# Output bias inside the output projection, and GpSimd's early layer-norm steps ahead of the second RoPE unit

## The chip, the cores and the metric

The program runs on the 8 cores of one Trainium2 chip. Each core holds half a sequence and no core talks to another. The metric is the device time in microseconds (us) of the slowest core. The engines are TensorE (PE, its weight loads PEld), VectorE (DVE), ScalarE (ACT), GpSimd (POOL) and SyncE (SP), which only issues DMAs.

## The reference

For `x` of shape (4, 4096, 1024):

```python
x = x + 0.5 * ffn(layernorm(x))       # r = sigmoid(xr Wr); k = relu(xk Wk)^2; r * (k Wv); xr, xk mix with the token before
x = x + attention(layernorm(x))       # 16 heads of 64, RoPE, window of 128 to both sides; out @ Wo + Wo_bias
x = x + 0.5 * ffn(layernorm(x))       # the same weights
```

In the kernel V's bias isn't added to V. As the softmax sums to one, it is multiplied by Wo once and added to Wo's bias. This joint output bias, 1024 numbers, is what the change is about.

## The kernel before

A core takes 18 token tiles of 128 (two are halo). They go through in pairs `p`. Five in-order instruction streams, one for each engine, meet at semaphores, and PSUM's eight banks are given out by a table that `psum_plan` writes ahead of time: whoever opens a bank waits until its last user has been evacuated.

- **Stage a**, the first FFN, pairs 0 to 8: TensorE does `keys`, `recept`, `values` of a pair. VectorE makes the mixed inputs of the next pair (`mix_d`, `mix_k`, `mix_r`, lines 831 to 852), the statistics of a later one (`stats`, lines 782 to 785) and adds the results (`gates`, lines 864 and 867). GpSimd turns a variance into a scale (`rstd`, lines 272 to 276), ScalarE applies it (line 600), and a DMA transposes the result for `mix_d`. After pair 5 `bias_product` (line 1169) multiplies V's bias, spread over 128 rows in `bvrep`, by Wo. In pair 6 `add_bias` (line 886) adds it to `borep`, which holds Wo's bias in every partition.
- **Attention**, `p` from 0 to 10 with eight steps `s`, one order of (p, s) written out for all engines. A step has on TensorE a unit of projections (Q, K: line 1149; V: line 1141; output projection W of token tile r: line 1159), the scores of one group of four heads (line 1190), and the weighted sum of the group of two steps ago (line 1207). A group goes from the scores to VectorE's row maxima (line 972), ScalarE's exponentials (line 692), VectorE's mask multiplication `window` (line 981, one step later), a DMA transposition of P into PT that SP issues (line 486), the weighted sum, and VectorE's `normalise` (lines 1013 to 1017).
- W of r = 2p - 4 stands at s = 1 and of r = 2p - 3 at s = 5. Its input comes by a DMA transposition (`attn_t`, line 492) that SP issues two steps ahead, behind a PT of that step. The residual is loaded into `xp`, `add_bo` (line 957) adds `borep` to it on VectorE at the end of step 2 (odd r) or 7 (even r), and `add_w` (line 965) adds the two banks of W.
- GpSimd does RoPE for most of Q and K, a unit at a time in three instructions (lines 330, 333, 348): two units K at s = 0, two at s = 2, then four of Q. For r up to 7 (`EARLY`) it also does the third layer norm's `rstd` in between. VectorE's `stats3` (lines 794 to 797) feeds it, ScalarE's `apply3` (line 608) waits for it, and behind `apply3` in ScalarE's order stand the evacuations of V (line 678), whose banks TensorE needs for the V units of s = 4.
- **Stage c**, the second FFN: pairs 1 and 2 between the last attention steps, pairs 3 to 8 alone.

```python
                for key in b_units(p, s):
                    rope(key)
                r = {0: 2 * p - 4, 2: 2 * p - 3}.get(s, 0)
                if 1 <= r <= EARLY:
                    rstd("c", r)
```

Of the kernel before, what the change touches and what calls it, by code (L numbers as in the profile page):

```python
# [18 lines left out]
EARLY = 7  # L19
# [7 lines left out]
def b_units(p, s):  # L27
    if p <= LAST:
        if s in (0, 2, 6, 7):
            kind, u = ("K", s) if s < 4 else ("Q", 2 * (s - 6))  # L30
            return [(kind, p, u), (kind, p, u + 1)]
        if s in (3, 4):
            return [("V", p, s - 3, 0), ("V", p, s - 3, 1)]
    elif s in (0, 2):
        return [("kc", p - 8, s), ("kc", p - 8, s + 1)]
    elif s in (3, 4):
        return [("rc", p - 8, s - 3, 0), ("rc", p - 8, s - 3, 1)]
    elif s in (6, 7):
        return [("vc", p - 8, s - 6, 0), ("vc", p - 8, s - 6, 1)]
    r = 2 * p - 4 if s == 1 else 2 * p - 3  # L40
    return [("W", r, 0), ("W", r, 1)] if 1 <= r <= 17 else []
# [22 lines left out]
def psum_plan():  # L64
    fill, count, turn = {}, [0] * 8, [0]

    def put(key, bank):
        fill[key] = (bank, count[bank])
        count[bank] += 1

    def rotate(key, banks):
        put(key, banks[turn[0] % len(banks)])
        turn[0] += 1

    every, three = list(range(8)), [5, 6, 7]
    u = [ffn_units("a", p) for p in range(LAST + 1)]
    for key in opening():
        rotate(key, every)
    for p in range(3, LAST + 1):
        for k in range(3):  # L80
            for key in u[p][k]:
                rotate(key, every)
        if p == 5:
            for h in range(2):
                rotate(("bo", h), every)
    for p in range(11):
        for s in range(8):
            for key in b_units(p, s):
                rotate(key, every if 8 * p + s < 12 else three)
            if group(p, s):  # L90
                r, g = group(p, s)
                for j in range(4):
                    put(("S", r, g, j), j)
            if 8 * p + s >= 2:
                before = group((8 * p + s - 2) // 8, (8 * p + s - 2) % 8)
                if before:
                    put(("O",) + before, 4)
    for p in range(3, LAST + 1):
        for keys in ffn_units("c", p):
            for key in keys:  # L100
                rotate(key, every)
    return fill
# [13 lines left out]
def build_nc():  # L116
# [56 lines left out]
        bufs["a"][n].append(at(name, shape, F16, off))  # L173
    lnb = at("lnb", [128, 8, 128], F16, C0 + 12544)
    l2_tm = [at(f"l2t{i}", [128, DM], F16, U0 + 78336 + 2 * K * i) for i in range(2)]
    borep = at("borep", [128, DM], F32, U0 + 83456)
    l3_tm = at("l3t", [128, DM], F16, U0 + 81408)

    xp = [at(f"xp{i}", [128, DM], F32, U0 + 4 * K * i) for i in range(2)]
# [15 lines left out]
    mask = at("masks", [128, 3, 256], BF16, K0 + 3072)  # L195
    ident = at("ident_sb", [128, 128], F16, K0 + 4608)
    bvrep = at("bvrep", [128, 8, 128], F16, K0 + 5376)
    mu = at("mu_sb", [128, 16], F32, K0 + 7424)
    qkb = at("qkb_sb", [128, 16], F32, K0 + 7488)
    bn = at("bn", [128, 4, 12], F32, K0 + 7552)  # L200
# [30 lines left out]
    def bank(key):  # L231
        return pb[FILL[key][0]]

    def evac_sem(key):
        return S[f"ev{FILL[key][0]}"]
# [22 lines left out]
    def gpsimd_program(g):  # L258
        def rstd(st, r):
            m = mv[:, r % 4, :]  # L260
            g.wait_ge(S[f"stat_{st}"], nth(st, r))
            norm(m, S[f"rstd_{st}"])
# [90 lines left out]
            rope(key)  # L353
        for p in range(2, LAST + 1):
            for s in (0, 2, 6, 7):
                for key in b_units(p, s):
                    rope(key)
                r = {0: 2 * p - 4, 2: 2 * p - 3}.get(s, 0)
                if 1 <= r <= EARLY:
                    rstd("c", r)  # L360
        for r in range(EARLY + 1, 18):
            rstd("c", r)

# [406 lines left out]
    def vector_program(v):  # L770
# [107 lines left out]
        v.tensor_scalar(qkb[:, 0:8], qkb[:, 0:8], 0.125, None, ALU.mult).then_inc(S["bias"], 1)  # L878
        v.wait_ge(S["dve"], own[0])
        def bias_rows():  # L880
            v.tensor_copy(bvrep[:, :, :], AP(vb, 0, [[8, 128], [1, 8], [0, 128]])).then_inc(S["bias"], 1)

        def add_bias(h):
            v.wait_ge(S["late"], 32)
            v.wait_ge(*full(("bo", h)))
            v.tensor_tensor(borep[:, 512 * h:512 * (h + 1)], bank(("bo", h)), borep[:, 512 * h:512 * (h + 1)],
                            ALU.add).then_inc(evac_sem(("bo", h)), 1)

        mix_d("a", 0)
        mix_k("a", 0)  # L890
# [31 lines left out]
        for p in range(3, LAST + 1):  # L922
            if p > 3:
                gates("a", p - 1, 1)
            if p == 6:
                add_bias(0)
                add_bias(1)
            square("a", p, 0)
            if p < LAST:
                stats("a", 2 * p + 2)  # L930
                stats("a", 2 * p + 3)
            square("a", p, 1)
            stats2(2 * p - 2)
            stats2(2 * p - 1)
            square("a", p, 2)
            square("a", p, 3)
            if p < LAST:
                mix_d("a", p + 1)
                mix_k("a", p + 1)
                mix_r("a", p + 1)  # L940
            gates("a", p, 0)
# [7 lines left out]
        v.wait_ge(S["gcos"], 32)  # L949
        v.tensor_scalar(sinr[:, :, 0, :], sinr[:, :, 1, :], -1.0, None, ALU.mult).then_inc(S["const"], 1)  # L950

        biased = {}

        def add_bo(r):
            x = xp[(r + 1) % 2]
            v.wait_ge(S[f"xl{r % 2}"], 16 * ((r + 1) // 2))
            step(v.tensor_tensor(x[:, :], x[:, :], borep[:, :], ALU.add))
            biased[r] = own[0]

        def add_w(key):  # L960
            _, r, h = key
            x = xp[(r + 1) % 2][:, 512 * h:512 * (h + 1)]
            v.wait_ge(*full(key))
            v.wait_ge(S["dve"], biased[r])
            v.tensor_tensor(x, bank(key)[:, :], x, ALU.add).then_inc(evac_sem(key), 1)

        def maxima(r, g):
# [54 lines left out]
        for p in range(11):  # L1022
            for s in range(8):
                for i, key in enumerate(b_units(p, s)):
                    if key[0] == "W":
                        add_w(key)
                    elif (key[0] == "Q" and p == 0) or (key[0] == "K" and p < 2):
                        rope(key)
                    if i == 0 and ahead:
                        window(*ahead)  # L1030
                        ahead = None
                if ahead:
                    window(*ahead)
                ahead = group(p, s)
                if group(p, s):
                    maxima(*group(p, s))
                before = group((8 * p + s - 2) // 8, (8 * p + s - 2) % 8) if 8 * p + s >= 2 else None
                if before:
                    normalise(*before)
                if s == 2 and 1 <= 2 * p - 3 <= 17:  # L1040
                    add_bo(2 * p - 3)
                if s == 7 and 1 <= 2 * p - 2 <= 17:
                    add_bo(2 * p - 2)
                if s == 1 and 1 <= 2 * p - 4 <= EARLY:
                    stats3(2 * p - 4)
                if s == 5 and 1 <= 2 * p - 3 <= EARLY:
                    stats3(2 * p - 3)
                if (p, s) == (8, 3):
                    mix_d("c", 1)
                if (p, s) == (8, 6):  # L1050
                    mix_k("c", 1)
                if (p, s) == (9, 1):
                    mix_r("c", 1)
                if (p, s) == (9, 3):
                    mix_d("c", 2)
                if (p, s) == (9, 5):
                    mix_k("c", 2)
                if (p, s) in ((9, 6), (9, 7)):
                    gates("c", 1, s - 6)
                if (p, s) == (10, 0):  # L1060
                    mix_r("c", 2)
                if (p, s) == (10, 3):
                    mix_d("c", 3)
                if (p, s) == (10, 4):
                    mix_k("c", 3)
                if (p, s) == (10, 5):
                    mix_r("c", 3)
                if (p, s) == (10, 6):
                    gates("c", 2, 0)
                if (p, s) == (10, 7):  # L1070
                    gates("c", 2, 1)
# [15 lines left out]
    def tensor_program(t):  # L1087
# [65 lines left out]
        def out_proj(key):  # L1153
            _, r, h = key
            if h == 0:
                t.wait_ge(S[f"atf{r % 2}"], 16 * ((r + 1) // 2))
            ps = open_bank(key)
            for c in range(8):
                last = t.matmul(ps[:, :], attn_fm[r % 2][:, c, :], wo[:, c, 512 * h:512 * (h + 1)],  # L1159
                                start=(c == 0), stop=(c == 7))  # L1160
            last.then_inc(S[f"full{FILL[key][0]}"], 1)

        def bias_product(h):
# [96 lines left out]
        for p in range(3, LAST + 1):  # L1260
            ffn_pair("a", p)
            if p == 5:
                bias_product(0)
                bias_product(1)

        for p in range(11):
            for s in range(8):
# [104 lines left out]
```

## Time and profile before

| | us |
|---|---|
| median of the runs | 808.84 (three runs: 808.33, 808.84, 813.05) |
| profiled execution, span of its slowest core (core 5) | 821.9 |
| profiled execution, span of the fastest core (core 0) | 795.2 |
| TensorE busy, core 5 | 719.6 (88%) |
| VectorE busy, core 5 | 607.0 (74%) |
| GpSimd busy, core 5 | 306.8 (37%) |

The span reaches from a core's first instruction to its last. The profiled execution's own time is its slowest core's span, 821.9 us, and what little lies around it, which the profile doesn't show; it was a slower execution than the three that were timed. Attention begins at about 234 us on core 5 and ends at about 673 us, overlapped at its end by stage c.

### The profile page before, as it was taken

To read this page: it belongs to the slowest core of one execution; us is meant where nothing else is said; L and a number is where in the kernel's file an instruction comes from. 1 tells how busy PE (TensorE), PEld (TensorE's weight loads), DVE (VectorE), ACT (ScalarE), POOL (GpSimd) and SP (SyncE) were. 2 spreads that over 40 slices of the span, in tenths; PEclk is the share of its full clock that TensorE was granted. 3 is DMA by queue.
4 is the path that set the end of the run, shared out by engine and by line. 5 is a ranking of instruction groups with operands and counts; after the bars stand their busy time and mean duration, and the time that the engine had idled before them with its cause. 6 is when DMAs were issued, how large, how long until landed. Compare 5 with 4: busy or idle time off the path is not lost.

```text
span 821.9 us, 17729 instructions; the slowest of 8 cores (795.2 to 821.9 us)
## 1 busy us (share of the span) xinstructions
PE 719.6 (88%) x5552; PEld 432.7 (53%) x5552; DVE 607.0 (74%) x1198; ACT 364.6 (44%) x667; POOL 306.8 (37%) x360
## 2 busy tenths in 40 slices
PE   0699999999999779898798888986798899999997
PEld 0474555565566645465455555552543445555553
DVE  2873988889864676879797878885887756678773
ACT  3443244433444755475756656662454223222231
POOL 3410232221110584959695969693700001110000
PEclk9899999999999988999999999997778788889999
DMA  9996489876980677779887888786677744323411
GB/s 183 204 166 101 158 197 189 202 156 126 217 181 14 117 109 132 159 154 156 168 168 156 179 143 160 162 142 116 137 171 167 160 143 147 114 74 122 128 53 77
DMA packets 207498, 119.36 MB, mean 145 GB/s; under 512 B 175152, under 2 KB 190000, under 8 KB 207408
## 3 DMA queue, kind: packets, MB, share of 16 engines
q1 hardware_dynamic: 191392, 103.30, 55.4%
q0 software_dynamic: 16016, 14.94, 13.9%
q8 instruction: 47, 0.77, 0.4%
q14 instruction: 43, 0.35, 0.2%
HBM read 57.40 MB, written 32.77 MB: 110 GB/s over the span
## 4 chain that ended last, share of the span: by engine, by line
PE 50%; DVE 17%; issue 10%; DMA 9%; POOL 7%; ACT 3%; SPq 2%; DVEq 1%; ACTq 0%; POOLq 0%
PE psum L1103 12%; PE psum L1115 10%; PE psum L1127 9%; PE psum L1149 8%; PE psum L1159 5%; DMA PT<-P 5%; PE psum L1141 3%; DVE psum L864 3%; DVE nmx L972 2%; POOL rt L333 2%; DVE P L981 2%; PE psum L1207 2%; PE psum L1190 2%; POOL qT L348 2%; DMA lnfa<-lta 2%
## 5 line engine op out<-in xcount | busy, mean ns | idle before, releaser
L692 ACT ACTIVATE P<-psum,nmx 128x384 bf16<-128x384 f32 x272 | 135.6, 583 | 124.7 <-DVE nmx L972 119.3
L272 POOL TENSOR_SCALAR mv<-mv 128x1 f32<-128x1 f32 x53 | 13.4, 253 | 377.8 <-DVE mv L785 274.4
L972 DVE TENSOR_REDUCE nmx<-psum 128x2 f32<-128x768 f32 x136 | 123.4, 947 | 23.2 <-PE psum L1190 23.0
L330 POOL TENSOR_TENSOR rt<-raw,cosr 128x512 f16<-128x512 f16 x60 | 75.3, 1255 | 70.2 <-ACT raw L665 62.8
L981 DVE TENSOR_TENSOR P<-P,masks 128x1024 bf16<-128x1024 bf16 x68 | 69.8, 1026 | 23.2 <-ACT P L692 22.8
L333 POOL TENSOR_TENSOR rt<-raw,sinr 128x512 f16<-128x512 f16 x60 | 80.2, 1337 | 0.0
L1159 PE MATMUL psum<-wo,atfm 128*128 128x512 f16 x272 | 69.8, 416 | 7.7 <-DMA atfm<-attm 7.5
L1103 PE MATMUL psum<-xkc,wk 128*128 128x256 f16 x512 | 67.9, 301 | 8.6 <-DVE xkc L843 5.6
L1141 PE MATMUL psum<-wqv,l2f 128*128 128x512 f16 x288 | 66.6, 384 | 9.8 <-ACT vaug L678 9.8
L665 ACT ACTIVATE raw<-psum,qkb_sb 128x256 f16<-128x256 f32 (+1 forms) x144 | 59.4, 475 | 30.8 <-PE psum L1149 24.9
L1127 PE MATMUL psum<-wv,kfa 128*128 128x512 f16 x288 | 63.3, 379 | 6.0 <-DVE kfa L857 6.0
L1103 PE MATMUL psum<-xka,wk 128*128 128x256 f16 x576 | 67.7, 281 | 0.2 <-issue 0.2
L1149 PE MATMUL psum<-l2f,wqk 128*128 128x256 f16 x576 | 67.2, 277 | 0.0
L1127 PE MATMUL psum<-wv,kfc 128*128 128x512 f16 x256 | 64.1, 413 | 2.6 <-DVE xc L867 2.6
L1103 PEld LDWEIGHTS psum<-xkc,wk 128*128 128x128 f16 x512 | 54.6, 107 | 21.0 <-issue 9.9
L1149 PE MATMUL psum<-l2f,wqq 128*128 128x256 f16 (+1 forms) x576 | 65.1, 274 | 0.0
L1115 PE MATMUL psum<-wr,xrc 128*128 128x512 f16 x256 | 63.3, 410 | 0.4 <-DVE xrc L852 0.4
L1115 PE MATMUL psum<-wr,xra 128*128 128x512 f16 x288 | 63.5, 379 | 0.0
L1103 PEld LDWEIGHTS psum<-xka,wk 128*128 128x128 f16 x576 | 58.1, 101 | 9.9 <-issue 0.4
L1149 PEld LDWEIGHTS psum<-l2f,wqk 128*128 128x128 f16 x576 | 56.1, 99 | 7.3
L1149 PEld LDWEIGHTS psum<-l2f,wqq 128*128 128x128 f16 x576 | 54.1, 100 | 7.3 <-issue 0.2
L1207 PE MATMUL psum<-vaug,PT 128*128 128x65 f16 x816 | 37.7, 198 | 22.4 <-DMA PT<-P 17.3
(91 smaller groups left out, 1029.3 us busy)
## 6 DMA issues: line engine op xcount, KB each, us to landing
xa<-x SPq DMA_DIRECT2D x18, 512.0 KB, 10.0
x<-xa SPq DMA_DIRECT2D x17, 512.0 KB, 5.4
xp<-x SPq DMA_DIRECT2D x17, 512.0 KB, 4.3
x<-xp SPq DMA_DIRECT2D x17, 512.0 KB, 4.5
xc<-x SPq DMA_DIRECT2D x16, 512.0 KB, 4.6
out<-xc SPq DMA_DIRECT2D x15, 512.0 KB, 2.9
ln<-l2t SPq DMA_DIRECT2D x18, 256.0 KB, 6.4
wk<-wk POOLq DMA_DIRECT2D x4, 512.0 KB, 20.5
```

What stands on the lines that cost most here:

```text
L330: g.tensor_tensor(AP(rt[0], ofs, tok(1)), AP(src, ofs, tok(1)), AP(cosr, 256 * tab + ofs, [[512, 128], [0, 2], [1, 128 * n]]), ALU.mult)
L333: g.tensor_tensor(AP(rt[1], ofs, tok(1)), AP(src, 256 + ofs, [[512, 128], [-256, 2], [1, 128 * n]]), AP(sinr, 512 * tab + ofs, [[1024, 128 ...
L665: last = a.activation(raw[u][:, b, lo:256], bank(key)[:, 256 * b + lo:256 * (b + 1)], AF.Identity, bias=qkb[:, c:c + 1], scale=1.0 if kind ...
L692: a.activation(P[n % 2][:, 384 * j:384 * (j + 1)], pb[j][:, 0:384], AF.Exp, bias=nmx[:, i:i + 1]).then_inc(S[f"ev{j}"], 1)
L972: v.tensor_reduce(nmx[:, 4 * (n % 2) + 2 * b:4 * (n % 2) + 2 * b + 2], AP(psum, 1024 * b, [[4096, 128], [512, 2], [1, 384]]), AX.X, ALU.ma ...
L981: v.tensor_tensor(edges, edges, AP(mask, 256 * kind, [[768, 128], [0, 4], [128, 2], [1, 128]]), ALU.mult).then_inc(S["gated"], 1)
L1103: last = t.matmul(ps[:, 256 * j:256 * (j + 1)], wk[:, c, 128 * (2 * u + j):128 * (2 * u + j + 1)], bufs[st]["xk"][place(st, p)][:, c, :], ...
L1115: last = t.matmul(ps[:, :], bufs[st]["xr"][place(st, p)][:, c, 128 * i:128 * (i + 1)], wr[:, c, 512 * h:512 * (h + 1)], start=(c == 0), st ...
L1127: last = t.matmul(ps[:, :], bufs[st]["kfm"][place(st, p)][:, c, 128 * i:128 * (i + 1)], wv[:, c, 512 * h:512 * (h + 1)], start=(c == 0), s ...
L1141: last = t.matmul(ps[:, :], ln2fm[p % 2][:, c, 128 * u:128 * (u + 1)], wqv[:, c, 512 * key[3]:512 * (key[3] + 1)], start=(c == 0), stop=(c ...
L1149: last = t.matmul(ps[:, 256 * b + lo:256 * (b + 1)], w[:, c, 128 * ch:128 * (ch + 1)], ln2fm[p % 2][:, c, lo:256], start=(c == 0), stop=(c ...
L1159: last = t.matmul(ps[:, :], attn_fm[r % 2][:, c, :], wo[:, c, 512 * h:512 * (h + 1)], start=(c == 0), stop=(c == 7))
```

## The change

The output bias is no longer added on VectorE. `add_bias` now leaves it as two f16 numbers: the rounded value in rows 0 to 63 of a new tile `bo2`, the remainder in rows 64 to 127. The output projection gets a ninth product, a 128 by 128 matrix `share` of 1/64 times `bo2`, into the same bank; `add_bo` is gone. On GpSimd the `rstd` of an even r stands between the two units of s = 0, not behind them; for odd r its place is the same as before.

```diff
         if p == 5:
-            for h in range(2):
+            for h in (1, 0):
                 rotate(("bo", h), every)
...
     def gpsimd_program(g):
...
-                for key in b_units(p, s):
+                for i, key in enumerate(b_units(p, s)):
                     rope(key)
-                r = {0: 2 * p - 4, 2: 2 * p - 3}.get(s, 0)
-                if 1 <= r <= EARLY:
-                    rstd("c", r)
+                    if (s, i) == (0, 0) and 1 <= 2 * p - 4 <= EARLY:
+                        rstd("c", 2 * p - 4)
+                    if (s, i) == (2, 1) and 1 <= 2 * p - 3 <= EARLY:
+                        rstd("c", 2 * p - 3)
...
         def bias_rows():
+            step(v.memset(share[:, :], 1.0 / 64))
...
         def add_bias(h):
             v.wait_ge(S["late"], 32)
             v.wait_ge(*full(("bo", h)))
-            v.tensor_tensor(borep[:, 512 * h:512 * (h + 1)], bank(("bo", h)), borep[:, 512 * h:512 * (h + 1)],
-                            ALU.add).then_inc(evac_sem(("bo", h)), 1)
+            cols = slice(512 * h, 512 * (h + 1))
+            step(v.tensor_tensor(borep[:, cols], bank(("bo", h)), borep[:, cols], ALU.add))
+            v.wait_ge(S["dve"], own[0])
+            step(v.tensor_copy(bo2[:, cols], borep[:, cols]))
+            v.wait_ge(S["dve"], own[0])
+            v.tensor_tensor(bo2[64:128, cols], borep[64:128, cols], bo2[64:128, cols], ALU.subtract
+                            ).then_inc(evac_sem(("bo", h)), 1)
...
             if p == 6:
+                add_bias(1)
                 add_bias(0)
-                add_bias(1)
...
-        def add_bo(r):
-            x = xp[(r + 1) % 2]
-            v.wait_ge(S[f"xl{r % 2}"], 16 * ((r + 1) // 2))
-            step(v.tensor_tensor(x[:, :], x[:, :], borep[:, :], ALU.add))
-            biased[r] = own[0]
...
             v.wait_ge(*full(key))
-            v.wait_ge(S["dve"], biased[r])
+            v.wait_ge(S[f"xl{r % 2}"], 16 * ((r + 1) // 2))
             v.tensor_tensor(x, bank(key)[:, :], x, ALU.add).then_inc(evac_sem(key), 1)
...
-                if s == 2 and 1 <= 2 * p - 3 <= 17:
-                    add_bo(2 * p - 3)
-                if s == 7 and 1 <= 2 * p - 2 <= 17:
-                    add_bo(2 * p - 2)
...
         def out_proj(key):
...
+            if r == 1:
+                t.wait_ge(*emptied(("bo", h)))
             ps = open_bank(key)
             for c in range(8):
-                last = t.matmul(ps[:, :], attn_fm[r % 2][:, c, :], wo[:, c, 512 * h:512 * (h + 1)],
-                                start=(c == 0), stop=(c == 7))
+                t.matmul(ps[:, :], attn_fm[r % 2][:, c, :], wo[:, c, 512 * h:512 * (h + 1)],
+                         start=(c == 0), stop=False)
+            last = t.matmul(ps[:, :], share[:, :], bo2[:, 512 * h:512 * (h + 1)], start=False, stop=True)
...
             if p == 5:
+                bias_product(1)
                 bias_product(0)
-                bias_product(1)
```

The tile `borep` moves in memory by 1 KB, and `bo2` and `share` are new; no load or store is added.

## Rows read from the trace of the kernel before

**Rows 1.** List of cores: span from first to last instruction, mean granted clock.

```profile
core 5: 821.9 us, clock 0.933
...
core 7: 804.4 us, clock 0.937
```

**Rows 2.** Waits of TensorE, core 5: who waited for whom, us, times, longest.

```profile
PE psum L1207 <- DMA PT<-P: 17.3, 19, 1.9
...
PE psum L1141 <- ACT vaug L678: 9.8, 3, 4.0
...
PE psum L1103 <- DVE xc L867: 2.9, 1, 2.9
```

**Rows 3.** Chain that ended last, 160 to 240 us: start, us, what.

```profile
173.69 1.28 DVE borep L886 x2
...
186.58 1.67 DVE xka L840 x8
188.34 1.22 DVE xka L843
...
206.20 7.07 PE psum L1127 x32
```

**Rows 4.** Costliest groups: line, engine, operation, tiles, shapes | busy, mean ns | idle.

```profile
L957 DVE TENSOR_TENSOR xp<-xp,borep 128x1024 f32<-128x1024 f32 x17 | 26.4, 1555 | 0.0
...
L881 DVE CAST bvrep<-vb_sb 128x1024 f16<-128x1024 f32 x1 | 0.7, 685 | 0.0
```

**Rows 5.** Timeline of TensorE at the full clock: start, us, work [idle before <-releaser].

```profile
304.92 0.52 PE L1207 MATMUL psum<-vaug,PT 128*128 128x65 f16 x12 [0.51 <-DMA PT<-P]
...
415.69 3.62 PE L1159 MATMUL psum<-wo,atfm 128*128 128x512 f16 x16
...
430.62 1.89 PE L1141 MATMUL psum<-wqv,l2f 128*128 128x512 f16 x8
435.71 2.74 PE L1141 MATMUL psum<-wqv,l2f 128*128 128x512 f16 x8 [3.20 <-ACT vaug L678]
...
560.48 0.52 PE L1207 MATMUL psum<-vaug,PT 128*128 128x65 f16 x12 [0.52 <-DMA PT<-P]
```

**Rows 6.** Timeline of TensorE at the granted clock of 0.81.

```profile
622.26 4.36 PE L1159 MATMUL psum<-wo,atfm 128*128 128x512 f16 x16 [0.39 <-DMA atfm<-attm]
...
632.85 2.27 PE L1127 MATMUL psum<-wv,kfc 128*128 128x512 f16 x8
```

**Rows 7.** Timeline of the other engines, pair 5, steps 1 to 4.

```profile
424.19 0.21 DVE L797 BATCH_NORM_AGGREGATE mv<-bn 128x2 f32<-128x12 f32 x1
...
426.14 1.15 POOL L348 TENSOR_TENSOR kT<-rt,rt 128x512 f16<-128x512 f16 x1
...
427.51 2.15 DVE L957 TENSOR_TENSOR xp<-xp,borep 128x1024 f32<-128x1024 f32 x1
...
429.59 1.64 DVE L981 TENSOR_TENSOR P<-P,masks 128x1024 bf16<-128x1024 bf16 x1
...
432.32 0.22 POOL L272 TENSOR_SCALAR mv<-mv 128x1 f32<-128x1 f32 x1
...
432.95 1.53 SPq L492 DMA_TRANSPOSE atfm<-attm  x1
...
433.84 1.24 ACT L608 ACTIVATE l3t<-xp,mv 128x1024 f16<-128x1024 f32 x1 [5.90 <-POOL mv L276]
```

**Rows 8.** Timeline of VectorE, pair 9, step 7.

```profile
644.57 1.22 DVE L957 TENSOR_TENSOR xp<-xp,borep 128x1024 f32<-128x1024 f32 x1
```

**Rows 9.** Windows: stretch, length, busy (x) by engine, PEclk, DMA share, GB/s; core 5, core 7.

```profile
300.00:430.00 130.00, 110.36 (x1112) 68.28 (x1108) 107.20 (x181) 76.88 (x159) 96.34 (x86) 0.96 0.83 157
...
300.00:430.00 130.00, 125.92 (x1116) 74.08 (x1115) 107.72 (x182) 77.00 (x159) 97.50 (x87) 0.81 0.81 157
```

**Rows 10.** Waits of TensorE, core 7.

```profile
PE psum L1207 <- DMA PT<-P: 12.5, 15, 2.0
...
PE psum L1141 <- ACT vaug L678: 1.6, 3, 1.1
```

More of the change, by code:

```diff
@@ L175, in build_nc @@
     l2_tm = [at(f"l2t{i}", [128, DM], F16, U0 + 78336 + 2 * K * i) for i in range(2)]
-    borep = at("borep", [128, DM], F32, U0 + 83456)
+    borep = at("borep", [128, DM], F32, U0 + 82432)
+    bo2 = at("bo2", [128, DM], F16, U0 + 85504)
     l3_tm = at("l3t", [128, DM], F16, U0 + 81408)
@@ L197, in build_nc @@
     bvrep = at("bvrep", [128, 8, 128], F16, K0 + 5376)
+    share = at("share", [128, 128], F16, K0 + 8096)
     mu = at("mu_sb", [128, 16], F32, K0 + 7424)
@@ L950, in vector_program @@
         v.tensor_scalar(sinr[:, :, 0, :], sinr[:, :, 1, :], -1.0, None, ALU.mult).then_inc(S["const"], 1)
-        biased = {}
-        def add_bo(r):
-            x = xp[(r + 1) % 2]
-            v.wait_ge(S[f"xl{r % 2}"], 16 * ((r + 1) // 2))
-            step(v.tensor_tensor(x[:, :], x[:, :], borep[:, :], ALU.add))
-            biased[r] = own[0]
         def add_w(key):
```

## The prediction

> **What bounds the kernel now.** I read the list of cores first: core 5 took 821.9 us at a mean granted clock of 0.933, core 7 804.4 us [rows 1]. The reader should keep in mind that cores of one execution differ by more than most edits are worth, so the change is summed on core 5 and checked on core 7. Then the waits of TensorE, since it is the busiest engine (88%): in the attention part it waits 17.3 us in 19 pieces for transposed probabilities (PT) and 9.8 us in three pieces for ScalarE's evacuations of V [rows 2]. VectorE doesn't end most of these waits by name, but it stands in the path of both. Then the chain of waits between 160 and 240 us, because `add_bias` lies there: the two adds of `add_bias` are on the chain, as are the mixing instructions behind them, and the chain changes over to TensorE's `values` only at 206.20 us [rows 3]. So stage a is bound by a loop through VectorE at that place, and attention by TensorE plus waits at the ends of longer loops. The change touches four places, one after the other.
>
> **1. `add_bias`, stage a: +2.6 us.** Before, its two adds take 1.28 us in all [rows 3]. After, each half is an add (0.64), a cast and a subtraction, with a wait of VectorE for itself before each of the last two. A cast of 1024 f32 numbers to f16 took 0.685 us [rows 4], so 512 take about 0.34 by half. The subtraction works on 64 of the partitions and two inputs; I take it like the add, 0.64, since its rows are as long and nothing here shows that fewer partitions take less. Such a wait costs about 0.09: the mixing multiplications end at 188.25 and their successor starts at 188.34 [rows 3]. A half is then 0.64 + 0.09 + 0.34 + 0.09 + 0.64 + 0.09 = 1.89, two are 3.8, less 1.3 is +2.5. Lower bound 1.5 (cast 0.2, subtraction 0.34, half the add), upper bound 3.8 (all three at the add's 0.64 or the cast's full 0.685, with 0.16 for a wait). The memset of `share` is a tenth at most. No cover: these are rows of the chain itself, TensorE's next `keys` wait for this VectorE work, and from 206.20 on TensorE runs without a gap into attention. The other order of the halves is costed at nothing: both banks are filled several microseconds before VectorE comes to them, and the next user of each is eight units later; that cover gone, it would cost one half, 1.9.
>
> **2. The ninth products: +7.7 us.** There are 34 more, 17 tiles by two halves. Sixteen products of 512 columns take 3.62 us and eight 1.89 [rows 5], so one more costs 1.73 / 8 = 0.216. At the granted clock of 0.81 it is (4.36 - 2.27) / 8 = 0.261 [rows 6]. On core 5 tiles 14 to 17 run at 0.81: 26 x 0.216 + 8 x 0.261 = 7.7. The weights of `share` load beside running products as all others do. Bounds: 3.5 if half of them falls into waits that stay, 8.9 if all are at the lower clock. What waits behind: `add_w` needs the full bank, 0.22 later for the first half and 0.43 for the second; step 1's scores and the weighted sum behind it slide by 0.43.
>
> **3. GpSimd's `rstd` ahead of the second K unit: -8.3 us.** It acts three times, for r = 2, 4 and 6; for odd r nothing moves. Take pair 5 [rows 7]: the statistics are ready at 424.40, GpSimd ends the first K unit at 427.29, but comes to `rstd` at 432.32. ScalarE's `apply3` has by then waited 5.90 us and starts at 433.84; behind it stand the evacuations of V, and TensorE waits 3.20 us for a bank [rows 5]. After, `rstd` (1.4 us from 432.32 to 433.7) runs from 427.4 to 428.8 and `apply3` starts 4.9 us earlier, which is more than the wait of 3.20. So the wait goes; all three add up to 9.8 [rows 2]. Late next is W at step 5: its transposition is issued at 432.95, behind the PT transposition that follows the mask multiplication at 429.59, and that multiplication stands directly behind the add of the bias, 427.51 to 429.66 [rows 7]. With that add gone it can start up to 2 us earlier, so the transposition lands some 2.5 us earlier, where TensorE arrives 3.2 earlier or a little more: about 0.5 comes back in each pair, 9.8 - 3 x 0.5 = 8.3. The price on GpSimd: the second K unit ends 1.4 later, but its scores stand at step 5 behind a whole W. Bounds: none (the statistics come too late, below) and 10.7, the 9.8 with the 0.85 that the products behind this wait took more than those ahead of it, 2.74 against 1.89 [rows 5].
>
> **4. The add of the bias gone: -6.0 and -1.2 us.** The 17 adds are 26.4 us of VectorE [rows 4], but that isn't what they are worth. The add stands between `normalise` and the next mask multiplication, on which a PT and TensorE's weighted sum a step later depend. Ten of TensorE's 19 waits for PT lie 6.9 to 9.0 us behind the start of such an add, the first 0.51 at 304.92, the last 0.52 at 560.48 [rows 5], together 7.1 of the 17.3. Each multiplication can start 1.2 to 2.1 us earlier, and no wait of the ten is over 1.4, so they go; as the next transposition can be late too, I credit 6.0. Bounds: 2 (the DMA queue, busy for four fifths of the time [rows 9], sets the landing) and 12 (half of the other nine waits too). In pair 9 the add of 1.22 us stands right ahead of the gating [rows 8] for which TensorE's `keys` wait 2.9 [rows 2]: -1.2.
>
> **The sum.** Core 5: +2.6 + 7.7 - 8.3 - 6.0 - 1.2 = -5.2 us. It is made against the profiled execution, whose own time is at least its span of 821.9 and 13 more than the median of the runs shown, 808.84; I carry the difference over in microseconds. Core 7 had the granted clock of 0.81 from 300 to 430 us, where TensorE was busy for 125.92 of 130 us against core 5's 110.36 [rows 9], so TensorE itself is the bound there. Its waits for V are 1.6 and for PT 12.5 [rows 10]. Twelve products at 0.261 and 22 at 0.216 are 7.9; the same share of PT waits as on core 5 gives 12.5 x 6.0 / 17.3 = 4.3; the sum is +2.6 + 7.9 - 1.6 - 4.3 - 1.2 = +3.4. The metric is the slowest core of a run. I forecast -4: nearly core 5's sum, since cores at the full clock lose the most to waits now, less a little because a run's slowest core may be at 0.81 through a part of attention. That is 805.
>
> **Rivals.**
> - *VectorE's relief reaches further* (faster). If its lateness also makes the other nine PT waits (10.2 us), half of them go, and nothing comes back: +2.6 + 7.7 - 9.8 - 7.1 - 5.1 - 1.2 = -12.9, 796. For it: VectorE is busy for 107 of 130 us [rows 9]. Against: transfers take much of that path.
> - *TensorE at 0.81 is the bound* (slower). Place: pairs 2 to 5; price: 4 x 0.261 = 1.04 a pair with no waits to remove, plus `add_bias`; it decides from the point where the slowest core of a run is one with 0.81 in attention: +3.4, 812. For it: core 7 [rows 9, 10]. Against: the longest span was core 5's, at 0.96 there.
> - *The low clock spreads.* More products leave less idle time, and the granted clock of 0.81 may last longer on the slowest core. A unit of 16 products takes 4.36 instead of 3.62, a fifth more [rows 5, 6]; 60 us more of it in stage c, where nothing waits, cost 60 x 0.17 = 10, so +6 in all, 815. For it: 0.81 did come on core 7 in the densest part. Against: the products add 1% to TensorE's work. The Trainium skill ("TensorE: Matmul & The Clock Gate", Part 1) tells of a limiter that takes a whole die to 13/16 of the clock under dense products of several of its cores. Of the trace, the size agrees (0.81), the whole die doesn't: core 5 stood at 0.96 while core 7 of the same die stood at 0.81 [rows 9].
> - *The moved `rstd` does nothing*, because GpSimd reaches it before the statistics: -5.2 + 8.3 = +3.1, 812. Against: in pair 5 they are 2.9 us early [rows 7].
>
> **Chances.** Forecast 0.50 (its own range 801 to 811), relief reaching further 0.17, TensorE at 0.81 0.18, spreading low clock 0.07, idle `rstd` 0.08. A measurement of this kernel tells about 1%, 8.1 us, from no change. Faster by more than that: most of the second case and the lower edge of the first, 0.21. Slower by more: half of the fourth and the edges of the third and fifth, 0.08. Within 1%: 0.71. The range reaches from the relief's 796 to 814, just short of the spreading clock.
>
> **What would show it.** In the changed profile: VectorE's stretch of `add_bias` of 3.8 us with TensorE's `values` of pair 7 some 2.5 later; 18 products a tile of W taking 4.05 us at the full clock; the three waits for V's evacuations gone, `apply3` of even r waiting under 1.5; the PT waits down from 17.3 to about 11. The prediction is wrong if W's waits for its transposed input grow by more than 1.5 in the sum, if PT waits stay, or if the slowest core's TensorE has no waits left to give.

## The result, and the profile after

The kernel with the change took 801.73 us (median of four runs, 799.72 to 804.22), the kernel before beside it 810.29 (four runs, 808.33 to 813.05). The ratio is 0.9881, with a 95% interval from 0.9851 to 0.9911: 1.2% faster, where 805.0 within 1% was forecast and 796 to 814 given as the range. The profiled execution's longest span is 800.4 us, on core 1.

List of cores after: span, mean granted clock.

```profile
core 1: 800.4 us, clock 0.970
...
core 5: 790.3 us, clock 0.973
...
core 7: 786.1 us, clock 0.977
```

Before, cores 5 and 7 stood at 0.933 and 0.937 [rows 1], with stretches at 0.81. After, no core has such a stretch. So cores are compared below only where both were at full clock or in the short stretches at half of it.

Waits of TensorE after, core 1: who waited for whom, us, times, longest.

```profile
PE psum L1207 <- DMA PT<-P: 24.0, 23, 4.1
...
PE psum L1124 <- DVE kfa L860: 8.0, 5, 2.3
...
PE psum L1158 <- DMA atfm<-attm: 5.6, 10, 1.2
...
PE psum L1100 <- DVE xc L870: 2.4, 2, 1.8
```

The waits for V's evacuation, 9.8 us before, have no line any more. Those for PT didn't shrink, though the prediction put them at about 11: 17.3 us [rows 2] became 24.0. The wait behind pair 9's gating went from 2.9 to 1.8, the longer of the two pieces of the last line.

Timeline of VectorE after, `add_bias`: start, us, work.

```profile
172.54 0.68 DVE L891 TENSOR_TENSOR borep<-psum,borep 128x512 f32<-128x512 f32 x1
173.33 0.43 DVE L893 CAST bo<-borep 128x512 f16<-128x512 f32 x1
173.86 0.69 DVE L895 TENSOR_TENSOR bo<-borep,bo 64x512 f16<-64x512 f32 x1
...
176.63 0.42 DVE L860 TENSOR_TENSOR kfa<-kfa 128x512 f16<-128x512 f16 x1
```

The stretch is 176.63 - 172.54 = 4.1 us, where 3.8 were forecast (and two adds took 1.28 before [rows 3]). The cast takes 0.43, more than half of the 0.685 for twice the columns [rows 4]; the subtraction on 64 partitions takes as long as the add on 128.

Timeline of TensorE after: start, us, work [idle before <-releaser].

```profile
208.83 8.75 PE L1124 MATMUL psum<-wv,kfa 128*128 128x512 f16 x32 [2.33 <-DVE kfa L860]
...
426.25 3.62 PE L1138 MATMUL psum<-wqv,l2f 128*128 128x512 f16 x16
...
431.08 0.52 PE L1207 MATMUL psum<-vaug,PT 128*128 128x65 f16 x12 [0.77 <-DMA PT<-P]
431.93 1.89 PE L1158 MATMUL psum<-wo,atfm 128*128 128x512 f16 x8 [0.33 <-DMA atfm<-attm]
433.66 0.38 PE L1160 MATMUL psum<-bo,share 128*128 128x512 f16 x1
433.87 1.89 PE L1158 MATMUL psum<-wo,atfm 128*128 128x512 f16 x8
435.60 0.38 PE L1160 MATMUL psum<-bo,share 128*128 128x512 f16 x1
```

Three things stand here. `values` of pair 7 waits 2.33 us for VectorE and then takes 8.75 us instead of the 7.07 [rows 3]. W with its 18 products lasts from 431.93 to 435.98, 4.05 us, as forecast. And the V units of pair 5 run without the wait of 3.20 us [rows 5].

Windows after and before, the same two kinds of place: stretch, length, busy (x) of TensorE, weight loads, VectorE, ScalarE, GpSimd, PEclk, DMA share, GB/s. First after, core 1: the start of that long `values`, and 240 us of attention.

```profile
209.30:212.70 3.40, 3.40 (x10) 1.20 (x9) 1.97 (x5) 2.95 (x5) 0.87 (x1) 0.50 1.11 293
...
312.00:552.00 240.00, 219.63 (x2264) 138.52 (x2263) 185.75 (x328) 152.55 (x317) 183.33 (x165) 0.99 0.89 166
```

Then before, core 5, in pair 5 directly behind the wait of 3.20 us for V.

```profile
436.60:440.00 3.40, 3.40 (x26) 1.32 (x25) 1.64 (x2) 2.42 (x5) 3.26 (x3) 0.50 0.49 152
```

Both short stretches are at a granted clock of 0.50, the level of 1.2 GHz, and both begin behind a wait of TensorE of over 2 us. Such a wait isn't enough by itself: on core 4 of e4, below, the same 2.33 us are followed by a `values` of 7.07 us at the full clock. The prediction had met it, as 0.85 us in the upper bound of its third term, and counted it nowhere. It turns out to be the largest term that the sum lacked.

Timeline of the other engines after, pair 5, steps 0 to 2.

```profile
420.05 1.15 POOL L350 TENSOR_TENSOR kT<-rt,rt 128x512 f16<-128x512 f16 x1
...
420.22 0.21 DVE L800 BATCH_NORM_AGGREGATE mv<-bn 128x2 f32<-128x12 f32 x1
...
421.29 0.54 POOL L274 TENSOR_SCALAR mv<-mv 128x1 f32<-128x1 f32 x1
...
424.58 1.26 ACT L611 ACTIVATE l3t<-xp,mv 128x1024 f16<-128x1024 f32 x1
425.71 1.10 ACT L681 ACTIVATE vaug<-psum 128x512 f16<-128x512 f32 x2
```

`rstd` now follows the first K unit, and `apply3`, which had waited 5.90 us [rows 7], starts without any wait.

**Where the time went.** Attention is cut at the first product of W of tile 1 and that of tile 13; what lies between holds 12 tiles, so 24 ninth products. Each line of the table is a mean over cores without a 0.81 stretch there (before: cores 0, 1, 4, 5; e3: 0 to 5; all others: eight cores). "Waits" are TensorE's idle pieces over 0.15 us, "own" is the length less the waits, "half" the time at a granted clock of 0.50. The experiments are described in the next section.

| us | length | waits | of these PT | V | W's input | own | half | own - 0.216 a ninth product - half / 2 |
|---|---|---|---|---|---|---|---|---|
| before | 253.7 | 33.2 | 13.8 | 9.0 | 4.1 | 220.6 | 14.3 | 213.5 |
| after | 238.8 | 19.2 | 12.8 | 0 | 3.5 | 219.5 | 1.7 | 213.5 |
| e1, order alone | 248.5 | 29.3 | 15.2 | 0.1 | 5.9 | 219.2 | 10.3 | 214.0 |
| e2, bias alone | 241.0 | 20.3 | 8.1 | 5.0 | 2.3 | 220.7 | 4.1 | 213.5 |
| e3, no product | 236.2 | 21.0 | 13.5 | 0 | 3.5 | 215.2 | 3.4 | 213.5 |
| e4, late split | 237.2 | 18.7 | 12.3 | 0 | 3.6 | 218.5 | 0.4 | 213.1 |
| e5, late split, maximum | 252.8 | 28.4 | 15.0 | 0.1 | 5.8 | 224.4 | 10.9 | 213.8 |
| e6, late split, statistics | 246.2 | 25.0 | 15.1 | 0 | 6.3 | 221.3 | 4.5 | 213.9 |
| e7, late split, doubled product | 239.8 | 15.9 | 9.0 | 0 | 4.1 | 223.8 | 0.0 | 213.4 |
| e8, late split, old order | 241.6 | 21.5 | 10.4 | 4.3 | 2.4 | 220.1 | 3.4 | 213.2 |
| e9, late split, halved maximum | 253.8 | 29.9 | 15.3 | 0 | 5.9 | 223.8 | 8.2 | 214.5 |
| e10, late split, no product | 237.0 | 21.1 | 13.3 | 0 | 3.9 | 215.9 | 5.1 | 213.4 |

The last column is the point of the table: it hardly moves (213.1 to 214.5) over twelve kernels. TensorE's own time is a constant, plus 0.216 for each product, plus half of the time at half clock. So the 14.9 us that this stretch lost are, to 0.2, 14.0 of waits and 12.6 / 2 = 6.3 of half clock, less 24 x 0.216 = 5.2 of products.

The other parts, again in means over cores without 0.81 there: stage a from pair 3's keys to the first K unit 135.3 to 140.3 (+5.0); from there to tile 1's W 72.8 to 72.3 (-0.5); from tile 13's W to the end of the last one 100.2 (cores 0 to 3) to 104.4 (+4.1). With the -14.9 the sum is -6.3. The median of all eight spans fell by 7.8 (803.2 to 795.4); the kernel before had six cores with 0.81 somewhere in attention, which is in the spans and not in the sum.

### The profile page after: what moved, and what is told of

Read it like the earlier page. It is cut to its first block, busy times and chain, and to the rows that moved or that the text cites. A ratio compares the mean times of both kernels' runs of the same rounds, so it can differ in the third digit from the quotient of the medians.

```text
span 800.4 us, 17774 instructions; the slowest of 8 cores (786.1 to 800.4 us)
## 1 busy us (share of the span) xinstructions
PE 701.4 (88%) x5586; PEld 427.8 (53%) x5586; DVE 580.2 (72%) x1186; ACT 364.0 (45%) x667; POOL 296.0 (37%) x360
## 4 chain that ended last, share of the span: by engine, by line
PE 34%; DVE 26%; DMA 16%; issue 13%; ACT 4%; SPq 3%; POOL 1%; DVEq 1%; ACTq 0%; POOLq 0%
PE psum L1146 8%; DMA PT<-P 8%; PE psum L1100 6%; PE psum L1158 6%; PE psum L1112 5%; DVE psum L867 4%; PE psum L1124 4%; DVE nmx L973 3%; DVE P L982 3%; DMA atfm<-attm 2%; ACT P L695 2%; DVE xkc L843 2%; DVE bn L785 2%; PE psum L1207 2%; PE psum L1138 2%
## 5 line engine op out<-in xcount | busy, mean ns | idle before, releaser
L332 POOL TENSOR_TENSOR rt<-raw,cosr 128x512 f16<-128x512 f16 x60 | 72.8, 1213 | 73.1 <-ACT raw L668 65.7
L982 DVE TENSOR_TENSOR P<-P,masks 128x1024 bf16<-128x1024 bf16 x68 | 64.2, 944 | 20.6 <-ACT P L695 20.0
L335 POOL TENSOR_TENSOR rt<-raw,sinr 128x512 f16<-128x512 f16 x60 | 75.3, 1255 | 0.0
L668 ACT ACTIVATE raw<-psum,qkb_sb 128x256 f16<-128x256 f32 (+1 forms) x144 | 59.5, 476 | 32.6 <-PE psum L1146 29.9
L1124 PE MATMUL psum<-wv,kfa 128*128 128x512 f16 x288 | 66.7, 393 | 8.0 <-DVE kfa L860 8.0
L1158 PE MATMUL psum<-wo,atfm 128*128 128x512 f16 x272 | 66.3, 388 | 5.9 <-DMA atfm<-attm 5.6
L1100 PE MATMUL psum<-xkc,wk 128*128 128x256 f16 x512 | 59.5, 277 | 8.8 <-DVE xkc L846 6.4
L1138 PE MATMUL psum<-wqv,l2f 128*128 128x512 f16 x288 | 64.8, 379 | 0.0
L1100 PEld LDWEIGHTS psum<-xka,wk 128*128 128x128 f16 x576 | 57.7, 100 | 10.5 <-issue 1.4
L1124 PE MATMUL psum<-wv,kfc 128*128 128x512 f16 x256 | 57.9, 383 | 6.1 <-DVE xc L870 4.1
L1100 PEld LDWEIGHTS psum<-xkc,wk 128*128 128x128 f16 x512 | 50.5, 99 | 17.2 <-issue 9.4
L1112 PE MATMUL psum<-wr,xrc 128*128 128x512 f16 x256 | 56.7, 379 | 0.0
```

The costliest lines, as they stand in the source:

```text
L332: g.tensor_tensor(AP(rt[0], ofs, tok(1)), AP(src, ofs, tok(1)), AP(cosr, 256 * tab + ofs, [[512, 128], [0, 2], [1, 128 * n]]), ALU.mult)
L335: g.tensor_tensor(AP(rt[1], ofs, tok(1)), AP(src, 256 + ofs, [[512, 128], [-256, 2], [1, 128 * n]]), AP(sinr, 512 * tab + ofs, [[1024, 128 ...
L668: last = a.activation(raw[u][:, b, lo:256], bank(key)[:, 256 * b + lo:256 * (b + 1)], AF.Identity, bias=qkb[:, c:c + 1], scale=1.0 if kind ...
L982: v.tensor_tensor(edges, edges, AP(mask, 256 * kind, [[768, 128], [0, 4], [128, 2], [1, 128]]), ALU.mult).then_inc(S["gated"], 1)
L1100: last = t.matmul(ps[:, 256 * j:256 * (j + 1)], wk[:, c, 128 * (2 * u + j):128 * (2 * u + j + 1)], bufs[st]["xk"][place(st, p)][:, c, :], ...
L1112: last = t.matmul(ps[:, :], bufs[st]["xr"][place(st, p)][:, c, 128 * i:128 * (i + 1)], wr[:, c, 512 * h:512 * (h + 1)], start=(c == 0), st ...
```

## The experiments

Ratios are against the kernel before, run beside each on the same chip, with 95% intervals. Lengths, waits and clocks of the stretch are those of the table above.

**e1: GpSimd's new order alone.** The kernel before with this one edit:

```diff
-                for key in b_units(p, s):
+                for i, key in enumerate(b_units(p, s)):
                     rope(key)
-                r = {0: 2 * p - 4, 2: 2 * p - 3}.get(s, 0)
-                if 1 <= r <= EARLY:
-                    rstd("c", r)
+                    if (s, i) == (0, 0) and 1 <= 2 * p - 4 <= EARLY:
+                        rstd("c", 2 * p - 4)
...
```

> The kernel before with only GpSimd's rstd of even r moved between the two K units. Theory A (the three waits of TensorE for V's evacuations are worth their 9.8 us and a little more, since the half-clock stretches that follow them go too): 8 to 11 us faster than before, the waits for V gone. Theory B (most of the gain is VectorE's relief, and what the moved rstd frees is taken back by W's or PT's transpositions): at most 4 us faster.

Ratio 0.9919 (0.9879 to 0.9960). Waits of TensorE, core 6:

```profile
PE psum L1208 <- DMA PT<-P: 20.4, 28, 2.3
...
PE psum L1160 <- DMA atfm<-attm: 7.0, 11, 1.3
```

The waits for V are gone (9.0 in the table), and the stretch is 5.2 us shorter. Most of a 5.0 that came back as other waits is PT's 1.4, W's input 1.8 and ScalarE's exponentials 1.7.

**e2: the bias alone.** The changed kernel with GpSimd's old order (the edit above, undone).

> The changed kernel with GpSimd's order as it was before: only the ninth product in place of the add. Theory A: +2.9 for the longer preparation, +7.7 for the products, -7.2 for the adds: 2 to 5 us slower than before, the three waits for V still there. Theory B: 3 to 6 us faster than before.

Ratio 0.9931 (0.9896 to 0.9966), with the whole loss of stage a in it. In the stretch PT fell from 13.8 to 8.1, 5.7 us, where the prediction credited 6.0. But V fell too, from 9.0 to 5.0, though nothing of GpSimd's order had changed. Adding the moved `rstd` (e2 to after) then takes V's 5.0 away and brings PT back from 8.1 to 12.8: the two parts don't add up.

**e3: no ninth product.** The changed kernel with eight products in W; the preparation of its rows stays, and the output bias is left out of the sum.

```diff
-                t.matmul(ps[:, :], attn_fm[r % 2][:, c, :], wo[:, c, 512 * h:512 * (h + 1)],
-                         start=(c == 0), stop=False)
-            last = t.matmul(ps[:, :], share[:, :], bo2[:, 512 * h:512 * (h + 1)], start=False, stop=True)
+                last = t.matmul(ps[:, :], attn_fm[r % 2][:, c, :], wo[:, c, 512 * h:512 * (h + 1)],
+                                start=(c == 0), stop=(c == 7))
```

> The changed kernel without the ninth products; the output bias is left out, its preparation stays. Theory A (TensorE binds between the waits, each product is on the path): 6 to 8 us faster than the changed kernel, about 794. Rival (the products fall into waits for PT that stay): under 4 us faster, waits for PT growing by the rest.

Ratio 0.9800 (0.9753 to 0.9847). In the stretch TensorE's own time is 4.3 less than after, its waits are 1.8 more: 2.6 us shorter in all. Two of its cores, 6 and 7, had 0.81 for some 145 us, though it gives TensorE the least work of all.

**e4: the late split.** The changed kernel with the cast, the subtraction and the memset moved from pair 6 to pair 8, where VectorE waits for TensorE's `values`; `add_bias` is the add alone again, and a semaphore of its own tells W that the rows are ready.

```diff
         def add_bias(h):
...
-            v.wait_ge(S["dve"], own[0])
-            step(v.tensor_copy(bo2[:, cols], borep[:, cols]))
...
             square("a", p, 3)
+            if p == LAST:
+                split_bias(1)
+                split_bias(0)
```

> The changed kernel with only the add of the bias left at its place in pair 6; the cast, the subtraction and the memset go to pair 8, behind the squares, where VectorE sat idle for 5 us. Theory A (VectorE's preparation lies on the chain of stage a): the stretch from pair 3's keys to the first K of attention falls from about 140.6 us back to 135 to 137, and the whole by 3 to 5 us against the changed kernel, about 798. Rival (that stretch grew for another reason, or attention takes it back): within 1 us of the changed kernel.

Ratio 0.9785 (0.9737 to 0.9834), median 791.52 us: it beats the kernel before and the changed one. Timeline of VectorE and TensorE, core 4:

```profile
174.12 1.28 DVE L890 TENSOR_TENSOR borep<-psum,borep 128x512 f32<-128x512 f32 x2
...
206.99 7.07 PE L1133 MATMUL psum<-wv,kfa 128*128 128x512 f16 x32 [2.33 <-DVE kfa L860]
...
226.95 0.69 DVE L901 TENSOR_TENSOR bo<-borep,bo 64x512 f16<-64x512 f32 x1 [0.46 <-DVE share L899]
...
229.86 0.70 DVE L867 SCALAR_TENSOR_TENSOR psum<-rsa,psum 128x512 f32<-128x512 f16 x1 [0.89 <-PE psum L1133]
```

The last two instructions of pair 7's gating show the place: even with the split in front of it, VectorE still waits 0.89 us for TensorE at 229.86. Stage a is back at 135.4 us, and `values` of pair 7 takes 7.07 again. All of stage a's loss was this placement.

**e5 and e6: an operation in the old add's place.** The late split with one more operation where `add_bo` stood: in e5 the maximum of `x` with itself (two operands from SBUF, 1024 columns, as the add had), in e6 two `bn_stats` whose result nobody reads (one operand, 0.68 us each), from tile 2 on behind a wait of VectorE for its own last instruction.

```diff
+        def extra(r):
+            x = xp[(r + 1) % 2]
+            v.wait_ge(S[f"xl{r % 2}"], 16 * ((r + 1) // 2))
+            step(v.tensor_tensor(x[:, :], x[:, :], x[:, :], ALU.max))
...
+                if s == 2 and 1 <= 2 * p - 3 <= 17:
+                    extra(2 * p - 3)
+                if s == 7 and 1 <= 2 * p - 2 <= 17:
+                    extra(2 * p - 2)
```

> The late split with a VectorE instruction put back where the add of the bias stood, of the same shape and with two inputs in SBUF: the maximum of the residual tile with itself, which changes nothing. Theory A (the add's worth is VectorE's time in the loop between the attention steps, and what it does to GpSimd beside it): attention from the first W to the thirteenth goes from 237 to 246 to 250 us, the whole about 11 us slower than the late split. Rival (the gain of dropping the add came from something else in the change): under 3 us slower.

> The late split with two statistics instructions on the residual tile in the add's place, 1.37 us together, one input each, the result not used. If VectorE's time at that place is what costs: the same loss as the identity maximum, 9 to 13 us in attention. If it is the contention of an instruction of two inputs with GpSimd and the lengthening of GpSimd's RoPE: less than half of that loss, with GpSimd's instructions as short as in the late split.

Ratios 1.0063 (1.0008 to 1.0118) and 0.9943 (0.9904 to 0.9981). The maximum gives everything back: the stretch is 15.6 us longer than e4's, 9.7 of it waits, and 5.3 for the 10.5 us more at half clock. The statistics give back 9.0. First e5's, then e6's lines by source: shortest, median, longest in ns.

```profile
L975 DVE TENSOR_TENSOR xp<-xp x17: 1212/1671/2136, 295.1 to 655.2; 128x1024 f32<-128x1024 f32 x17
...
L335 POOL TENSOR_TENSOR rt<-raw,sinr x60: 1142/1151/2133, 273.1 to 591.1; 128x512 f16<-128x512 f16 x60
```

```profile
L976 DVE BATCH_NORM_STATS2 scrap<-xp x17: 683/683/686, 297.1 to 649.1; 128x6 f32<-128x512 f32 x17
...
L336 POOL TENSOR_TENSOR rt<-raw,sinr x60: 1143/1151/1611, 274.3 to 585.6; 128x512 f16<-128x512 f16 x60
```

With two operands from SBUF, both engines lose: the maximum takes up to 2.14 us instead of 1.21, a RoPE instruction up to 2.13 instead of 1.15. With one, the operation takes 0.68 whatever GpSimd does. So 9 us are what some 1.4 us of VectorE's time at this place cost. The other 6.6 go with the second operand, which brings contention and also a longer operation (1.64 us in the mean against 2 x 0.68).

How the two meet can be read instruction by instruction. Timeline of VectorE and GpSimd in e5, core 5:

```profile
338.23 1.15 POOL L332 TENSOR_TENSOR rt<-raw,cosr 128x512 f16<-128x512 f16 x1
338.32 2.14 DVE L975 TENSOR_TENSOR xp<-xp 128x1024 f32<-128x1024 f32 x1
339.34 2.13 POOL L335 TENSOR_TENSOR rt<-raw,sinr 128x512 f16<-128x512 f16 x1
...
363.80 1.15 POOL L335 TENSOR_TENSOR rt<-raw,sinr 128x512 f16<-128x512 f16 x1
364.85 1.21 DVE L975 TENSOR_TENSOR xp<-xp 128x1024 f32<-128x1024 f32 x1
```

They don't slow each other down, they wait in turn. The maximum at 338.32 starts while a RoPE instruction still has 1.06 us to run. That one keeps its 1.15, and the maximum takes its own 1.21 plus these 1.06, less 0.13. The next RoPE instruction, started during the maximum, ends 1.01 behind the maximum's end. At 364.85 the RoPE instruction is nearly over, and the maximum takes 1.21. Over the eight cores, all 86 maxima that began with over 0.2 us of a RoPE instruction left follow this sum within 0.01 us, and all 97 RoPE instructions that began during a maximum end 1.01 to 1.02 behind it.

**e7: the product doubled.** The late split with the ninth product issued twice and `share` at 1/128.

> The late split with the ninth product done twice with half the weight, 34 products more. Theory A (in attention the products mostly fall into waits for transposed probabilities, behind the thirteenth W they are on the path): 1 to 3 us more from the first to the thirteenth W and 2 to 3 behind it, 3 to 5 in all. Rival (TensorE binds, as the prediction priced it): 7 to 8 us in all.

Ratio 0.9817 (0.9692 to 0.9942). TensorE's own time rose by 5.3 us, 0.22 for each of 24. The waits fell by 2.8, so the stretch grew by 2.6.

**e8: the late split with GpSimd's old order.**

> The late split with GpSimd's rstd behind both K units as in the kernel before. Theory A (the moved rstd and the dropped add free partly the same time): 2 to 4 us slower, the three waits for V back at about 5 us. Rival (they add up): 6 to 8 us slower, as the order alone gained.

Ratio 0.9860 (0.9780 to 0.9941). Waits of TensorE, core 4:

```profile
PE psum L1146 <- ACT vaug L680: 4.3, 3, 2.1
```

The stretch is 4.4 us longer than e4's: 2.8 of waits (V +4.3 and ScalarE's exponentials +1.2, against PT -1.9 and W's input -1.2), the rest half clock. With the add gone, the moved `rstd` is worth 2.2 (e2 to after) to 4.4 us.

**e9: the maximum in halves.** e5 with two maxima of 512 columns, in two different steps.

```diff
-                if s == 2 and 1 <= 2 * p - 3 <= 17:
-                    extra(2 * p - 3)
+                if s in (2, 3) and 1 <= 2 * p - 3 <= 17:
+                    extra(2 * p - 3, s - 2)
...
```

> The late split with the identity maximum cut into two instructions of 512 columns that stand in two different steps of a unit (the same columns in all, the same two operands from SBUF). If what costs is VectorE's total time and the contention of two-operand instructions with GpSimd, the stretch from the first projection of W to the last but one stays near that of the unit with the whole maximum (253.5 us): 250 to 255 us, ratio to before 0.995 to 1.006. If what costs is that one step's mask multiplication comes late by 1.6 us in one piece, two pieces of about 0.85 us, each with slack to be made up in before the next step, cost less than half of it: 243 to 246 us, ratio 0.985 to 0.992.

Ratio 1.0032 (0.9986 to 1.0079), the stretch 253.8 us. By the numbers that is the first theory, but the run doesn't settle it, since the halves weren't half as long:

```profile
L975 DVE TENSOR_TENSOR xp<-xp x34: 679/1433/1635, 299.7 to 657.8; 128x512 f32<-128x512 f32 x34
```

A half takes 0.68 us alone and mostly 1.43 beside GpSimd. The price, some 0.75 us, is again the rest of the RoPE instruction that is running (the halves mostly start 0.26 behind its start: 1.15 - 0.26 - 0.13), so it is paid per instruction and not per column. VectorE was busy for 223.6 us of the stretch instead of e5's 208.8 (means of eight cores), and the length grew by 1.0 only. So neither VectorE's total nor the single late piece explains the size alone; what remains of that question is open.

**e10: the late split without the ninth product.** The edit of e3 on e4; the output bias is again left out.

> The late split without the ninth product: the output bias is left out of the sum, the preparation of its rows stays. If the product runs in TensorE's waits once VectorE has no addition, 0 to 2 us less than the late split's 237.1 us in that stretch and 1 to 3 us less behind it, 1 to 4 us in all, ratio to before 0.973 to 0.978. If TensorE binds there and each product costs its row's time (34 of .216 us, 7.3 us), 7 to 8 us faster than the late split: ratio near 0.969.

Ratio 0.9805 (0.9741 to 0.9869), not to be told from e4's. The stretch is 237.0 against 237.2: without 24 products TensorE's own time is only 2.6 less, because it stood 4.7 us longer at half clock, and its waits are 2.4 more. Behind the stretch, where 10 products lie, it is 99.9 against 103.2.

## Why the prediction was right, and where it was wrong

It forecast -4 us from a sum of -5.2 for core 5; the medians say -8.6. The time lies in the range, 3.3 below the forecast and just beyond the 1% within which it was put. The sum in its own terms, with 24 of the 34 products in the stretch of the table, and the waits of the third and fourth term (-8.3 and -6.0) in one line:

| term | forecast | measured |
|---|---|---|
| `add_bias`, stage a | +2.6 | +5.0 |
| waits in the stretch | -14.3 | -14.0 |
| 24 products in it | +5.2 | +5.2 |
| half clock in it | 0 | -6.3 |
| ahead of it, K unit to W | 0 | -0.5 |
| behind it (10 products +2.5, gating -1.2) | +1.3 | +4.1 |
| sum | -5.2 | -6.5 |

The sum comes near only because its misses nearly cancel: +2.4 in stage a and +2.8 behind the stretch against -6.3 of half clock. That is luck.

The other 2 us of the -8.6, and perhaps more, may be the clock of the kernel before. Of its executions that count in the ratios of e1 to e10, 26 had every core's mean granted clock over 0.955, with a median of 806.5 us. Another 13 had one or two pairs of cores at 0.93 to 0.95, with 811.8. The four beside the result took 808.3 to 813.1, and no clock of theirs is on record. As far as these other executions tell, up to some 4 us of the -8.6 aren't the change's. The ratios of the experiments are mixed in the same way; the table of the stretch, which leaves cores at 0.81 out, is the better measure.

**1. `add_bias`: mis-sized by a factor of two.** The stretch on VectorE was as worked out (4.1 instead of 3.8). Missing was what the longer wait does to TensorE: its waits in stage a rose by 3.2, its own time by 1.9, and of this 1.7 is half clock (2.1 to 5.5 us of it). Nearly all of the wait is at `values`, not at the `keys` that the prediction named. The memset has no part in it: it took 0.17 us at 56.1, ahead of this stretch. e4 takes all of it back, so it was no part of the price of the idea; the prediction saw that nothing covered the place, and no more.

**2. The products: the price per product was right.** 0.216 was forecast, 0.22 measured in e7. What they cost in time depends on the rest. Leaving them out shortens the stretch by nothing in e10 and by 2.6 in e3. From e1 to e5, where VectorE has an operation in the add's place, they go with 4.3 in the stretch and 3.3 behind it (100.7 to 104.1), 7.6 against the 7.7 of the prediction. With the add gone, TensorE's waits and the clock take most of it in the stretch. Behind it they keep at least their price: 3.4 from e10 to e4 for ten products (2.2), where single cores of e4 lie between 99 and 106.

**3. The moved `rstd`: the mechanism right, its worth not.** V's waits went, and `apply3` lost its wait altogether. But of what is late next, the prediction named W's input alone and priced it at 1.5. In e1, W's input took 1.8, PT 1.4 and ScalarE's pieces (its exponentials and its evacuations of Q and K) 2.2 back; in the changed kernel, PT alone took back 4.7 of V's 5.0. The lower limit that it gave, no gain at all, didn't come.

**4. The add: right in size at PT, wrong in reach.** Alone (e2) it takes 5.7 from the PT waits, 6.0 forecast. It takes 7.2 more that no term had: V -4.0, W's input -1.8, ScalarE's pieces the rest. One cause is that GpSimd no longer waits behind the add: RoPE instructions take 1.23 us in the mean in this stretch with the add gone, 1.30 before. The two K units ahead of the `rstd` of an even r took 8.5 us before and 7.7 in e2, so it came 0.8 sooner, where each wait for V shrank by 1.3. Timeline of GpSimd before, core 5, beside the add of 427.51 [rows 7]:

```profile
428.54 2.13 POOL L333 TENSOR_TENSOR rt<-raw,sinr 128x512 f16<-128x512 f16 x1
```

What made up the other 0.5 is open. Then the moved `rstd` spends the PT gain: alone (e2) PT fell as forecast, with the moved `rstd` it went back to 12.8 of 13.8. So the step that took the PT gain as independent of the third term failed. Its own sign, PT at about 11, didn't come, and "if PT waits stay" is one of the signs of being wrong that the prediction gave. That the waits came out at -14.0 in sum is two errors that cancel: too little for the add, too much for the order. (The lower bound of this term took the DMA share of 0.83 [rows 9] for the queue's; it is the mean of 16 DMA engines.)

**Behind the stretch** the -1.2 at the gating of pair 9 was the wrong size in the end. `keys` waited 1.1 less for `xc` (3.2 to 2.1, cores 0 to 3 before), but a wait of `values` for `xc` that grew from 3.2 to 4.1 took most of it back, and the scores waited longer for ScalarE's exponentials (5.3 to 6.7). TensorE's waits there rose by 2.1 in all.

**The term that was missing** is the half clock. In the twelve kernels it goes with the waits: 14.3 us of it at 33.2 us of waits, 8 to 11 at 28 to 30, 3 to 5 at 20 to 25, 0 to 2 below 20. That fewer waits are its cause isn't shown: it is read from this order and from the place of the stretches behind long waits, and no run set the clock by itself. If it is so, each us of wait that went here was worth about 1.45 us (14.0 + 6.3 for 14.0), as half of the time at half clock is lost.

**Rivals.** *VectorE's relief reaches further* came nearest in size, but not by its mechanism: the PT waits didn't halve. *TensorE at 0.81* and *the low clock spreads* have no place in the profiled execution after, where no core was at 0.81. The Trainium skill ("TensorE: Matmul & The Clock Gate", Part 1) ties 13/16 of the clock to a whole die with three cores in dense products. The size agrees here. In the profiles it came on pairs of cores, for a part of the time (2 and 3, 4 and 5, 6 and 7 before; 6 and 7 in e3). In two other executions a whole die had about that mean clock: cores 4 to 7 at 0.81 to 0.83 in one of e2 (880.3 us), cores 0 to 3 at 0.81 in one of e6 (885.8). No core of the changed kernel's four executions was under 0.966, but one of e4's six had a pair at 0.93 and another a pair at 0.94, so less waiting doesn't bring it on each time, nor does it keep it away. What brings it on is open. *The moved `rstd` does nothing* is out by e1.

## What to carry to other kernels

As an estimate, price a wait on TensorE at its length plus half of the half-clock time that stands behind it: look up the granted clock of the few us after each long wait before costing its removal or its growth. Terms that were each priced on the old kernel don't add up where they act on the same loop: what one edit frees, the next one spends, so work out the second edit on the kernel after the first. And preparatory work belongs where its engine waits anyway: moving it two pairs later was worth 5 us here, all that the change had cost that stage.

## What was not expected of the hardware

- A VectorE instruction with two f32 operands in SBUF took 0.68 us (512 columns) or 1.21 (1024) alone. Beside RoPE on GpSimd it took 1.38 and 1.80 in the mean of eight cores, and the RoPE instructions that it met in e5 1.59 instead of 1.15. The Trainium skill ("GPSIMD Engine Reference", section 1, Specifications) says that GpSimd shares its SBUF interfaces with VectorE, with contention for instructions that read two SBUF inputs; the traces agree, and `bn_stats` with one input shows none. The rows of e5 show it as a wait in turn: whichever instruction started first keeps its time, and the other takes what is left of it on top.
- Cutting such an instruction in two made it dearer, as each half meets a RoPE instruction of its own: 42.6 us for 34 halves against 27.8 for 17 whole ones.
- Fewer partitions made nothing cheaper (0.69 us for a subtraction on 64), and a cast of half as many columns took 0.43, not 0.34.
